# Edge loop of a graph layer: two spans of 24 nodes a step, sums in column halves, leaky step as a relu plus a second score product

### What is the reference?

```python
xn = _layernorm(x)                       # 3125 nodes x 256
# 53125 edges, sorted by dst; s0, s1: rows of xn[src] after a linear step; h0, h1: tensor product 1
h0, h1 = _lin(h0, h1, lh0, lh1)
sc = jax.nn.leaky_relu(h0) @ lsc * INV_MUL                      # 64 scores
full = jnp.concatenate([sc, jnp.zeros((sc.shape[0], 3 * MUL))], axis=-1)
act = jax.nn.softmax(full, axis=-1)
o0, o1 = _fctp(h0, h1, sh1, t2_00, t2_11, t2_01, t2_10)
msgs = act * jnp.concatenate([o0, o1.reshape(o1.shape[0], 3 * MUL)], axis=-1)
agg = jax.ops.segment_sum(msgs, dst, num_segments=N)
x = x + (xn + agg) + mix(xn)             # mix: attention-like product over heads
x = x + ffn(_layernorm(x))               # 2 of 8 experts for each node
```

### Which lines change?

The span of a group is two spans of 24 nodes, one for each half of the 512 edges, each with its own base. `scatter` sums two tiles into each span, with one matmul for each half of 64 columns of the stationary operand; the products with the three vector coefficients and with the scalar one have only the columns that are used. VectorE adds two spans for a group. The leaky step, max(h, 0.01 h), is written as 0.99 relu(h) + 0.01 h: the relu is ScalarE's copy out of PSUM, and 0.01 h times the score weights is a second product from `zt`, with composed weights `w_hs`, in halves of 64 columns. The four coefficients are formed by one multiplication with the inverse, from exponentials that are multiplied with the edge vector ahead of it. The order of TensorE's and VectorE's parts within a step is another, and `zt` has five buffers.

```diff
-    TG, WIN = 4, 40
+    TG, WIN = 4, 24
+    NWI = 2
...
+            def straight_mm(s, z):
+                for tt in range(TG):
+                    for q in range(0, 128, 64):
+                        mm = pe.matmul(score_ps(s)[q:q + 64, tt * (M + 1):(tt + 1) * (M + 1)],
+                                       zt[:, z, tt * 128 + q:tt * 128 + q + 64], w_hs[:, :], start=(tt == 0), stop=False,
+                                       skip_group_check=True)
+                return mm
...
-            def scatter_mm(s, r):
-
-                n = 3 * WIN
-                for col, lhs0, coef0 in ((0, 128, 1), (n, 0, 0), (2 * n, 256, 3)):
-                    for tt in range(TG):
-                        lo = (tt * 5 + coef0) * WIN
-                        mm = pe.matmul(ps3[:, s, col:col + n], xg[:, r, tt, lhs0:lhs0 + 128], sel[:, s, lo:lo + n],
-                                       start=(tt == 0), stop=(tt == TG - 1))
+                for h in range(NWI):
+                    mm = scatter_mm(s, r, range(h * TG // NWI, (h + 1) * TG // NWI), sel[:, s, :], WIN, h * 6 * WIN)
+                return mm
+
+            def scatter_mm(s, r, tiles, weighed, w, col0):
+
+                for slot, lhs0, coef0, coefs in ((0, 128, 3, 1), (1, 0, 0, 3), (4, 256, 3, 2)):
+                    for tt in tiles:
+                        lo = (tt * 5 + coef0) * w
+                        for q in range(0, 128, 64):
+                            mm = pe.matmul(ps3[q:q + 64, s, col0 + slot * w:col0 + (slot + coefs) * w],
+                                           xg[:, r, tt, lhs0 + q:lhs0 + q + 64], weighed[:, lo:lo + coefs * w],
+                                           start=(tt == tiles[0]), stop=(tt == tiles[-1]))
                 return mm
...
-                ends_with(main.turned, scatter(i, k - 5), project(i, k), turn_hid(i, k - 1), scores(i, k - 2), turn_z(i, k + 1))
+                if group(i, k - 2):
+                    if not isinstance(i, int) or k >= 4:
+                        pe.wait_ge(main.exp, RING * i + k - 3)
+                    turn_mix(mix_tile(i, k), k % 2)
+                ends_with(main.turned, scatter(i, k - 5), straight(i, k - 2), scores(i, k - 2), turn_hid(i, k - 1), project(i, k),
+                          turn_z(i, k + 1))
...
+            def hidden_of(s):
+                f = f_bank(s).rearrange("p (t f) -> p t f", f=128)
+                return act.activation(hid[:, :, :], f[:, :, M:128], ACT.Relu)
...
-            def hidden_of(s):
-                h = hid[:, s, :, :]
-                return dve.scalar_tensor_tensor(out=hid[:, s, :, :], in0=h, scalar=0.01, in1=h, op0=ALU.mult, op1=ALU.max)
...
+            def e_unit_of(s, g):
+
+                return dve.tensor_tensor(e_unit[:, s, :, 0:3], edge_r[:, bass.ds(TG * g, TG), :],
+                                         e0[:, s, :, M].unsqueeze(2).to_broadcast([128, TG, 3]), ALU.mult)
...
+            def coefficients_of(s):
+                return dve.tensor_tensor(coef_ps(s)[:, :, 0:4], e_unit[:, s, :, :],
+                                         coef_ps(s)[:, :, 4].unsqueeze(2).to_broadcast([128, TG, 4]), ALU.mult)
...
-                add_to(agg[:, :, bass.ds(base, WIN)], o % 2).then_inc(main.added, 1)
+                add_to(agg[:, :, bass.ds(base, WIN)], o % 2, h * 6 * WIN, WIN).then_inc((main.half_added, main.added)[h], 1)
...
+                add(i, k - 6, 0)
                 hots(i, k - 4)
-                add(i, k - 6)
-                weights(i, k - 4)
-                hidden(i, k - 1)
-                vector_weights(i, k - 4)
+                coefficients(i, k - 4)
+                messages(i, k - 4)
+                add(i, k - 6, 1)
+                if group(i, k - 4) and not group(i, k - 6):
+                    dve.wait_ge(main.coef, RING * i + k - 3)
                 weigh(i, k - 4)
-                messages(i, k - 3)
```

More of the change, by code:

```diff
@@ L75, in gps_layer_kernel @@
     FAR = 4000.0
+    assert LAST > (NWI - 1) * GE // NWI
     SHORT = 1e-4
@@ L167, in gps_layer_kernel @@
         edge_r = sb(graph, "edge_r", [128, NT, 3])
-        base_i = sb(graph, "base_i", [1, G], I32)
+        base_i = sb(graph, "base_i", [1, NWI, G], I32)
         iota_w = sb(graph, "iota_w", [128, WIN])
@@ L171, in gps_layer_kernel @@
         w_q = sb(graph, "w_q", [128, M])
+        w_hs = sb(graph, "w_hs", [128, M + 1])
         w_sc = sb(graph, "w_sc", [128, 2, M + 1])
@@ L176, in gps_layer_kernel @@
         kv = sb(graph, "kv", [128, 2, 128])
-        dlow = sb(graph, "dlow", [G, 1])
-        dhigh = sb(graph, "dhigh", [G, 1])
-        dspread = sb(graph, "dspread", [G, 1])
+        dlow = sb(graph, "dlow", [G, NWI])
+        dhigh = sb(graph, "dhigh", [G, NWI])
+        dspread = sb(graph, "dspread", [G, NWI])
         short = sb(graph, "short", [128, 1])
@@ L215, in gps_layer_kernel @@
         prod = sb(loop, "prod", [128, TG, M, 3])
-        zt = sb(loop, "zt", [128, 2, GE])
-        hid = sb(loop, "hid", [128, 2, TG, M])
-        hid_t = sb(loop, "hid_t", [128, 2, TG // 2, 128])
+        zt = sb(loop, "zt", [128, 5, GE])
+        hid = sb(loop, "hid", [128, TG, M])
+        hid_t = sb(loop, "hid_t", [128, TG // 2, 128])
         e0 = sb(loop, "e0", [128, 2, TG, M + 1])
@@ L223, in gps_layer_kernel @@
         norm = sb(loop, "norm", [128, TG])
+        e_unit = sb(loop, "e_unit", [128, 2, TG, 4])
         hot = sb(loop, "hot", [128, 2, TG, WIN])
-        sel = sb(loop, "sel", [128, 2, (TG * 5 + 1) * WIN])
+        sel = sb(loop, "sel", [128, 2, TG * 5 * WIN])
         xn_t = sb(loop, "xn_t", [P, D])
         xn_tt = sb(loop, "xn_tt", [128, 2, P])
-        mixed = sb(loop, "mixed", [P, D])
+        mixed = sb(loop, "mixed", [128, D])
         loc_w = sb(loop, "loc_w", [128, TG])
-        rr_w = sb(loop, "rr_w", [128, 2, TG, 3])
         pick_m = sb(loop, "pick_m", [128, 2, 3])
-        w_up = sb(loop, "w_up", [128, 128])
         loop.close()
+        w_up = mixed[:, 0:128]
+        rr_w = hot[:, 1, :, 0:6].rearrange("p t (a m) -> p a t m", a=2)
         ring.close()
@@ L337, in gps_layer_kernel @@
         main.turned = sem("turned")
-        main.inverse, main.weight = sem("inverse"), sem("weight")
-        wide.hot, wide.eo = sem("wide_hot"), sem("wide_eo")
+        main.inverse, main.half_added = sem("inverse"), sem("half_added")
+        wide.hot, wide.eo = sem("hot[:, 0, :, :]"), sem("wide_eo")
         wide.zt_ps, wide.f_ps, wide.hid_ps, wide.scores, wide.scattered = (
@@ L538, in _ @@
                                (d_t[:, M:128], 0.0), (c_t[:, 0:M], 0.0), (w_sc[:, :, :], 0.0),
+                               (w_hs[:, M:M + 1], 0.0),
                                (hx[:, :, :, 128:129], 1.0)):
@@ L736, in _ @@
             tables((ps2[:, 0, 0:512], dst_f[:, :], 1, 0), (ps2[:, 0, 512:1024], loc_f[:, :], 1, 0))
-            pe.transpose(ps1[0:1, 1, 0:G], dlow[:, 0:1], ident[0:G, 0:G])
-            pe.transpose(ps1[0:1, 1, 128:128 + G], dspread[:, 0:1], ident[0:G, 0:G]).then_inc(spread_col, 1)
+            for h in range(NWI):
+                pe.transpose(ps1[0:1, 1, h * G:(h + 1) * G], dlow[:, h:h + 1], ident[0:G, 0:G])
+            for h in range(NWI):
+                mm = pe.transpose(ps1[0:1, 1, (NWI + h) * G:(NWI + h + 1) * G], dspread[:, h:h + 1], ident[0:G, 0:G])
+            mm.then_inc(spread_col, 1)
             pe.wait_ge(w_copied, 1)
@@ L754, in _ @@
             pe.matmul(pw[:, 128:192], c_t[:, :], W["tp2_w10"], start=False, stop=True)
+            pe.matmul(pw[:, 384:384 + M], ba_t[:, :], W["lin_scalar_w"], start=True, stop=True)
             pe.matmul(pw[0:M, 192:256], d_t[:, 0:M], W["tp2_w10"], start=True, stop=True).then_inc(w_mm, 1)
@@ L807, in project, with project_mm @@
                     return
-                s = o % 2
                 pe.wait_ge(main.zt_sb, RING * i + o + 1)
-                return project_mm(s)
-            def project_mm(s):
+                return project_mm(o % 2, o % 5)
+            def project_mm(s, z):
                 for tt in range(TG):
-                    mm = pe.matmul(f_bank(s)[:, tt * 128:(tt + 1) * 128], zt[:, s, tt * 128:(tt + 1) * 128], w_f[:, :],
+                    mm = pe.matmul(f_bank(s)[:, tt * 128:(tt + 1) * 128], zt[:, z, tt * 128:(tt + 1) * 128], w_f[:, :],
                                    start=True, stop=True)
@@ L846, in turn_hid_mm @@
                     mm = pe.transpose(ps1[:, 1, c * 128:(c + 1) * 128],
-                                      hid[:, s, 2 * c:2 * c + 2, :].rearrange("p t f -> p (t f)"), ident[:, :])
+                                      hid[:, 2 * c:2 * c + 2, :].rearrange("p t f -> p (t f)"), ident[:, :])
                 return mm
@@ L854, in scores, with straight @@
                 pe.wait_ge(main.hid_t, RING * i + o + 1)
-                turn_mix(mix_tile(i, o + 2), o % 2)
                 return scores_mm(o % 2)
+            def straight(i, o):
+                if not group(i, o):
+                    return
+                return straight_mm(o % 2, o % 5)
```

(116 more changed lines are left out.)

### What does the profiler show before the change?

One profiled execution on the slowest core, in us unless ns is written; L12 is line 12 of the kernel. 1 busy time (PEld: TensorE's weight loads), 2 busy tenths in 40 slices (PEclk: granted clock), 3 DMA queues, 4 the chain that ended last, 5 costly groups with the idle time before them and its releaser, 6 DMA issues.

```text
span 1097.4 us, 27399 instructions
## 1 busy us (share of the span) xinstructions
PE 1028.6 (94%) x8801; PEld 976.4 (89%) x8802; DVE 761.6 (69%) x1950; ACT 636.3 (58%) x1994; POOL 646.0 (59%) x730
## 2 busy tenths in 40 slices
PE   1679999999999999999999978999999999999996
PEld 1569999999999999999999757999999999999995
DVE  7989999999999999999997887233333333333331
ACT  4557556565555555565544868655565555655561
POOL 6677777777777777777751314444454444444442
PEclk9989999999999999999999989999999999999998
DMA  9333333333333333333330454862222222222221
GB/s 236 113 96 99 110 109 112 109 114 114 110 114 106 114 114 112 113 114 106 104 86 2 134 180 169 301 192 38 38 38 33 34 38 38 33 34 37 38 33 19
DMA packets 46221, 105.27 MB, mean 96 GB/s; under 512 B 13585, under 2 KB 24386, under 8 KB 43985
## 3 DMA queue, kind: packets, MB, share of 16 engines
q0 software_dynamic: 30720, 69.24, 25.6%
q1 hardware_dynamic: 15428, 35.09, 10.0%
q10 hardware_dynamic: 26, 0.33, 0.1%
HBM read 87.68 MB, written 16.94 MB: 95 GB/s over the span
## 4 chain that ended last, share of the span: by engine, by line
PE 54%; POOL 20%; issue 14%; DVE 7%; DMA 2%; ACT 1%; POOLq 0%; SPq 0%; DVEq 0%; ACTq 0%
POOL xg L593 20%; PE ps L1066 18%; PE ps L1080 17%; PE ps L881 6%; PE ps L814 2%; PE ps L861 1%; PE ps L801 1%; PE ps L1050 1%; PE ps L930 1%; DMA xg<-xn_rows,idx_st 1%; PE ps L938 1%; DMA x_sb<-in_x 1%; PE ps L846 1%; PE ps L931 1%; PE ps L1006 1%
## 5 line engine op out<-in xcount | busy, mean ns | idle before, releaser
L593 POOL DMA_INDIRECT xg<-xn_rows,idx_st x416 | 408.3, 981 | 131.2 <-issue 123.6
L881 PE MATMUL ps<-sel,xg 128*128 128x120 f32 x2496 | 296.4, 275 | 0.1
L881 PEld LDWEIGHTS ps<-sel,xg 128*128 128x128 f32 x2496 | 287.2, 192 | 0.8 <-DVE sel L1693 0.3
L1438 ACT ACTIVATE ht_sb<-ps,b_cur 128x128 f32<-128x128 f32 x448 | 128.1, 369 | 169.2 <-PE ps L1066 169.2
L1066 PEld LDWEIGHTS ps<-xst,w_st 128*128 128x128 f32 x1792 | 208.7, 192 | 4.6 <-issue 1.8
L1066 PE MATMUL ps<-xst,w_st 128*128 128x128 f32 x1792 | 209.3, 275 | 1.3 <-ACT ht_sb L1438 1.1
L695 POOL DMA_INDIRECT out<-y_sb,put_st x56 | 108.9, 1945 | 160.1 <-DVE y_sb L2068 146.8
L1080 PE MATMUL ps<-w_sb,ht_sb 128*128 x880 | 198.9, 379 | 0.0
L1230 ACT ACTIVATE zt<-ps 128x512 f32<-128x512 f32 x104 | 62.2, 598 | 206.1 <-PE ps L801 206.1
L1080 PEld LDWEIGHTS ps<-w_sb,ht_sb 128*128 128x128 f32 x880 | 163.6, 191 | 19.9
L2065 DVE TENSOR_TENSOR y_sb<-ps,b_bc 128x256 f32<-128x256 f32 x55 | 23.4, 425 | 177.0 <-PE ps L1080 170.5
(11 more groups left out here) (309 smaller groups left out, 1359.6 us busy)
## 6 DMA issues: line engine op xcount, KB each, us to landing
w_sb<-in_L_ffn_W SPq DMA_DIRECT2D x16, 1024.0 KB, 6.7
xg<-xn_rows,idx_st POOLq DMA_INDIRECT x416
x_sb<-in_x SPq DMA_DIRECT2D x5, 560.0 KB
xn_rows<-xn_sb SPq DMA_DIRECT2D x5, 560.0 KB
xn_t<-xn_rows SPq DMA_DIRECT2D x25, 112.0 KB
expert_in_rows<-xf_sb SPq DMA_DIRECT2D x12, 224.0 KB
out<-x_sb SPq DMA_DIRECT2D x12, 224.0 KB
b_bc<-in_L_ffn_b SPq DMA_DIRECT2D x1, 1024.0 KB, 4.8
```

The costliest lines, as they stand in the source:

```text
L593: pool.indirect_dma_start(xg[:, s, tt, M:M + D], None, xn_dram, bass.IndirectOffsetOnAxis(ap=idx_st[:, s, tt:tt + 1], axis=0)).then_inc(ma ...
L881: mm = pe.matmul(ps3[:, s, col:col + n], xg[:, r, tt, lhs0:lhs0 + 128], sel[:, s, lo:lo + n], start=(tt == 0), stop=(tt == TG - 1))
L1438: ins = act.activation(ht_sb[:, o % 2, c, :], h_of(c), ACT.Gelu, bias=b1_cur[:, o % 2, c:c + 1])
```

### What were the times without the change?

| | before |
|---|---|
| median of 3 runs | 1097.39 us (1096.86 to 1100.38) |
| profiled execution | 1099.15 us, its span 1097.4 us |
| TensorE matmuls busy | 1028.6 us, 94% |
| VectorE busy | 761.6 us, 69% |
| ScalarE busy | 636.3 us, 58% |
| GpSimd busy | 646.0 us, 59% |
| mean granted clock of TensorE | 0.986 |
| chain that ended last, by engine | PE 54%, POOL 20%, issue 14%, DVE 7% |

### Faster or slower?

The kernel needs nearly the same time, 0.24% more.

The changed kernel took 1099.84 us in the median of 8 runs (1098.55 to 1104.1), the kernel before 1097.79 us beside it: a ratio of 1.0024, 95% interval 1.0013 to 1.0036. It is slower by about 2.6 us.

The account below looks back on a forecast made before the run. GpSimd's gathers, 5.06 us a step, were taken to bound the steady loop, with gain about zero there. Only the steps after the last gather gained: 1097.4 - 6 = 1091.5 us, range 1085 to 1097.

Parts of the forecast that it names:

- the gathers on GpSimd set the pace of the steady loop: Steady edge loop: GpSimd issues gathers back to back, one every 1.25 us, four to a step, 5.06 us a step.
- The sizes on TensorE: TensorE's step: sums fall from 2.8 to about 1.6 us; the second score product adds 8 pairs, 0.5 us.
- halves of 64 columns overlap: TensorE's sums and second score product: a pair of halves takes 0.06 to 0.07 us, estimated from overlapping 32-column pieces.
- the way to the slower side that was named: TensorE: 64-column halves do not overlap, a step takes about 6 us, the kernel about 1190 us; slower given 0.10.
- The first step that failed: Steady loop: TensorE and VectorE fall to some 4.3 us a step, under the gathers' unchanged 5.06; gain about zero.
- the drain: About seven steps after the last gather, some 25 us, paced by TensorE and VectorE: 0.8 us less each, about 6 us.

### Why was the prediction wrong?

The main cause of the slower time is the length of TensorE's loop. Halving the columns of the sums and adding a second score product in halves took one turn of the loop (ten steps) from 916 to 1724 instructions. From some length between about 1564 and 1724 on, the turn is fetched again each time it begins (57 instruction packets between 170 and 500 us, none before), and TensorE stands for 2.5 to 3.0 us at each new turn. With the second score product put back into whole matmuls, about 1564 instructions a turn, the pauses vanished and the kernel took 1096.5 us, a ratio of 0.9971 to the kernel before where the change has 1.0024. With TensorE's loop written out as one straight run, the halves kept, the pauses vanished too, and the ratio was 0.9991 (0.998 to 1.0002). With nothing but the turn doubled to 1830 instructions, the kernel before itself got such pauses and became slower, 1.0055.

The Trainium skill, Runtime: NRT & Kernel Launch, section Instruction fetch mechanics, says that a taken branch to code outside the fetched window makes the engine wait for a fetch. The traces agree for turns of 1724 and 1830 instructions, with 2.2 to 3.0 us a turn. Turns of 916 and 1564 instructions, which also end in a branch, began again with no pause and no packet.

Point by point:

- That the gathers on GpSimd set the pace of the steady loop, and not TensorE, held. VectorE waited 37.5 us for gathered rows between 100 and 500 us where it had waited 14.8 us, and with the second product whole and no pauses the gathers of 170 to 500 us were as many and as long as before (263, at 952 and 951 ns).
- The sizes on TensorE held nearly: the sums of a group fell from 2.88 to 1.64 us (forecast 2.8 to 1.6), and the second score product took 0.65 to 0.68 us (forecast 0.5). That halves of 64 columns overlap had been carried over from pieces of 32 columns; it came true: the second score product took 0.65 us in halves and 1.11 us whole. So the way to the slower side that was named, halves one after another at about 1190 us, did not come about.
- The first step that failed: both engines come to lie under the gathers, "which stay: gain in the steady loop about zero". The gathers did not stay: from the first to the last they took 540.5 us instead of 535.0 us. The step had no term for the code: nearly twice the TensorE instructions, in a loop that runs eight turns. The seven pauses sum to 19.2 us between 100 and 500 us; 4.9 us came through, as the lateness of the last gather. That the slack of the steps took up the rest is an inference.
- How a pause of TensorE costs GpSimd time is read from the traces, and no run took it apart: VectorE falls behind (it waited 23.3 us for TensorE's transposes where it had waited 1.1 us) and drifts past the gathers; a gather that begins under a VectorE product or message ends only 0.82 to 0.85 us after it (37 of 40 long gathers). From 170 us on such gathers lost 7.3 us in the changed kernel, 0.8 us before.
- The Trainium skill, SBUF — State Buffer, section SBUF: two separate sides, says that of a VectorE instruction with two SBUF inputs and a GpSimd instruction that reads SBUF, the one that starts first holds a shared pair of ports for its whole length and blocks the other. The constant 0.82 us behind VectorE's end agrees with that.
- The second step that failed was a size: the drain, the steps that follow the last gather, was to give 6 us, at 0.8 us for each of seven steps. It gave 1.5 us: the last addition to the node sums ended 25.7 us after the last gather instead of 27.2 us. In the kernel before TensorE waited there only once, for 0.9 us, and two groups' sums began 3.1 us apart (583.82 and 586.95 us). In the changed kernel they began 2.8 us apart: the sums took 1.2 us less, but the second score product came into the step, and in the last steps TensorE waited for VectorE.

TensorE's rows in the drain, first of the kernel before (L881), then of the changed kernel (L905):

```profile
583.82 2.83 PE L881 MATMUL ps<-sel,xg 128*128 128x120 f32 x24
...
586.95 8.79 PE L881 MATMUL ps<-sel,xg 128*128 128x120 f32 x72
...
587.71 1.64 PE L905 MATMUL ps<-sel,xg 128*64 128x24 f32 x48
...
590.52 1.64 PE L905 MATMUL ps<-sel,xg 128*64 128x24 f32 x48
593.30 1.64 PE L905 MATMUL ps<-sel,xg 128*64 128x24 f32 x48 [1.14 <-DVE sel L1720]
```

The sums take 1.64 us of each step of the changed kernel; at its end TensorE waits 1.14 us for VectorE's next weighing, where in the kernel before the last three groups' sums follow one another in one stretch of 8.79 us.

### What carries over to other kernels?

Before an operation in a hardware loop is split into smaller pieces, count the instructions of the loop's turn on that engine: here a turn of about 1564 TensorE instructions stayed and one of 1724 was fetched again each time, and the kernel was half a per cent faster with one product left whole. Work taken from engines that do not set the pace brought nothing in the steady loop here; what it could bring lay in the drain, and there a second engine became the limit once the first was relieved. A pause on an engine with slack can still reach the pacing one, as the traces read here, when a third engine drifts past it.

### What did the runs show of the hardware?

- The fetching of instructions shows as packets of 16 KB in a queue of its own: 27, 36, 58, 85 and 101 packets in the five kernels, and none between 170 and 500 us where a turn has 916 or about 1564 instructions.
- Two halves of 64 columns overlap: the second score product, 65 moving columns in both forms, took 0.65 us in 16 instructions on halves and 1.11 us in 8 on whole columns. The fall of a group's sums, from 24 instructions in 2.88 us to 48 in 1.64 us, holds fewer moving columns as well (120 before, 24 to 72 after).
- A gather that begins under a VectorE product or message, with over 0.23 us of it left, is lengthened and ends 0.82 to 0.85 us after it (37 in the changed kernel, of its 40 long gathers); it took up to 0.8 us more. In the changed kernel from 60 us on, 92 gathers began under a reduction, a weighing or an addition with over 0.23 us of it left, and none of these was over 1.05 us.
